# A per-sequence factor multiplied into a stored ratio by its last product, instead of into each tile where the ratio is used

**Trace summary.** How to read it: one execution, slowest core, us unless ns; L and a number is a source line. 1 busy time by engine, 2 the same in 40 slices (tenths; PEclk the granted TensorE clock), 3 DMA queues, 4 the chain that set the end, 5 groups by cost and what they waited for, 6 DMA issues and landing times.

```text
span 1207.3 us, 28009 instructions
## 1 busy us (share of the span) xinstructions
PE 972.0 (81%) x5998; PEld 791.2 (66%) x6017; DVE 788.7 (65%) x1632; ACT 694.4 (58%) x1196; POOL 626.0 (52%) x660
## 2 busy tenths in 40 slices
PE   4987788468887887766069999999898997888884
PEld 4987788434443443655058878888787886777773
DVE  6996999378888885665364564646556556555651
ACT  4989779767777775322064464545445455545641
POOL 2789798534444442477534544544544444444431
PEclk9999899889999998555579999999999999999997
DMA  6363632130000000111297567585866858867532
GB/s 205 115 209 110 220 96 71 34 116 18 17 26 17 17 18 18 71 44 44 56 332 194 108 144 208 100 217 116 213 125 175 201 124 228 198 145 190 119 53 35
DMA packets 107092, 143.33 MB, mean 119 GB/s; under 512 B 14848, under 2 KB 64384, under 8 KB 106912
## 3 DMA queue, kind: packets, MB, share of 16 engines
q1 hardware_dynamic: 86864, 98.88, 25.7%
q0 software_dynamic: 20176, 43.84, 19.1%
HBM read 112.22 MB, written 30.46 MB: 118 GB/s over the span
## 4 chain that ended last, share of the span: by engine, by line
PE 40%; issue 5%; DVEq 1%; DVE 1%; SPq 1%; DMA 1%; ACTq 1%; ACT 1%; POOL 0%; POOLq 0%
PE ps_e_gate L1501 4%; PE ps_rows_T L1492 4%; PE ps_e_out L1501 4%; PE ps_e_gate L1502 4%; PE ps_e_gate L1503 4%; PE ps_e_up L1501 4%; PE ps_e_up L1503 4%; PE ps_e_up L1502 4%; PE ps_e_out L1503 3%; PE ps_e_out L1502 3%; PE ps_hidden_T L1528 2%; PE ps_e_out L1505 1%; PE ps_e_out L1506 1%; DVEq L1328 1%; DMA e_stage_down<-in_L_ffn_Wd 1%
## 5 line engine op out<-in xcount | busy, mean ns | idle before, releaser
L1453 POOL DMA_INDIRECT out<-s_x,e_target x80 | 134.1, 1677 | 221.6 <-issue 148.1
L797 POOL TENSOR_TENSOR hidden_ln<-hidden,s_ln 128x512 f32<-128x512 f32 x64 | 89.9, 1406 | 130.4 <-DVE hidden L845 130.4
L1437 POOL DMA_INDIRECT s_x<-rows,e_index x81 | 94.3, 1165 | 75.4 <-POOL e_index L1434 75.4
L1501 PE MATMUL ps_e_gate<-e_gate_up_high,e_rows_T_high 128*128 x320 | 113.7, 355 | 0.0
L1595 ACT ACTIVATE s_x<-ps_e_out 128x512 f32<-128x512 f32 x80 | 47.3, 592 | 112.4 <-PE ps_e_out L1506 111.7
L1614 DVE TENSOR_TENSOR e_gate_up_low<-e_stage_gate_up,e_gate_up_high (+1 forms) x64 | 61.3, 958 | 61.0 <-ACT e_gate_up_high L1566 35.7
L1501 PE MATMUL ps_e_up<-e_gate_up_high,e_rows_T_high 128*128 x320 | 99.4, 311 | 0.2 <-DVE e_gate_up_low L1614 0.2
L1502 PE MATMUL ps_e_gate<-e_gate_up_low,e_rows_T_high 128*128 x320 | 99.5, 311 | 0.0
L1503 PE MATMUL ps_e_gate<-e_gate_up_high,e_rows_T_low 128*128 x320 | 99.4, 311 | 0.0
L1502 PE MATMUL ps_e_up<-e_gate_up_low,e_rows_T_high 128*128 x320 | 99.0, 309 | 0.0
L1503 PE MATMUL ps_e_up<-e_gate_up_high,e_rows_T_low 128*128 x320 | 98.9, 309 | 0.0
(11 more groups left out here) (219 smaller groups left out, 3188.7 us busy)
## 6 DMA issues: line engine op xcount, KB each, us to landing
e_stage_gate_up<-in_L_ffn_Wg SPq DMA_DIRECT2D x32, 384.0 KB, 5.6
e_stage_gate_up<-in_L_ffn_Wu SPq DMA_DIRECT2D x32, 384.0 KB, 6.8
s_x<-in_gate_T SPq DMA_DIRECT2D x16, 512.0 KB, 5.5
s_x<-in_up_T SPq DMA_DIRECT2D x16, 512.0 KB, 5.0
s_x<-in_down_T SPq DMA_DIRECT2D x16, 512.0 KB, 5.1
e_stage_down<-in_L_ffn_Wd SPq DMA_DIRECT2D x32, 256.0 KB, 2.9
e_stage_down<-in_L_ffn_Wd SPq DMA_DIRECT2D x64, 128.0 KB, 4.5
key<-in_side_T SPq DMA_DIRECT2D x16, 256.0 KB, 5.6
```

Of the source, the lines that this page charges most:

```text
L797: nc.gpsimd.tensor_tensor(hp[:, par, n * 512:(n + 1) * 512], h[:, n % 2, :], S["ln"][:, n * 512:(n + 1) * 512], ALU.mult).then_inc(hp_done, 1)
L1437: nc.gpsimd.indirect_dma_start(x[:, n, :], None, S["rows"], bass.IndirectOffsetOnAxis(idx[:, n:n + 1], 0), bounds_check=TOKENS + P - 1).th ...
L1453: nc.gpsimd.indirect_dma_start(S["out"], bass.IndirectOffsetOnAxis(to[:, n:n + 1], 0), y[:, n, :], None, bounds_check=TOKENS + P - 1, oob_ ...
L1501: nc.tensor.matmul(out, lhs_hi[:, at], rhs_hi(k), start=(k == 0), stop=False)
```

**Starting point.**

| what | value |
|---|---|
| time, median of 3 runs | 1207.49 us (1206.05 to 1211.04) |
| profiled execution, its own time | 1209.27 us |
| its span in the trace | 1207.3 us |
| TensorE busy | 972.0 us (81%) |
| VectorE busy | 788.7 us (65%) |
| ScalarE busy | 694.4 us (58%) |
| GpSimd busy | 626.0 us (52%) |
| feed-forward from 360 to 442 us: VectorE, ScalarE, TensorE, GpSimd busy | 68.51, 63.18, 70.02, 35.90 us |
| routing from 482 to 585 us: VectorE, ScalarE, TensorE, GpSimd busy | 63.15, 25.08, 63.52, 64.61 us |

**Computes.**

```python
def _bi_wkv(r, k, v, w, u, time_emb):
    tf = jax.nn.sigmoid(jnp.sum(time_emb, axis=-1))[:, None, None]
    decay = jnp.exp(-jnp.exp(w))[None, :] * (0.5 + 0.5 * tf[:, :, 0])
    ...                                   # forward and backward scans over time: nf, df, nb, db
    num = nf + nb - ekv + euk * v
    den = df + db - ek + euk
    base = jax.nn.sigmoid(r) * (num / jnp.maximum(den, 1e-08))
    return base * (0.8 + 0.2 * tf)

x = x + ffn0(_bi_wkv(x, side, side, L0_w, L0_u, cond), ...)
x = x + ffn1(_bi_wkv(x, side, side, L1_w, L1_u, cond), ...)
```

**Patch.** The factor `tfs` is multiplied into the ratio by the last product of the mix, as the scalar of a three-operand instruction. In feed-forward and in routing the gate is then one instruction instead of two, which writes `o` directly; the semaphore between the two in routing and its buffer are gone, and ScalarE's tanh waits for `mixed` instead of `gated`. `tfs` holds 4 columns instead of 16. The diff:

```diff
--- before.py
+++ after.py
@@ -142,9 +142,7 @@
             link(nc.vector.tensor_scalar(time[:], time[:], 0.5, 0.5, ALU.mult, ALU.add))
             link(nc.vector.tensor_scalar(half[:], time[:], 0.5, 0.5, ALU.mult, ALU.add))
 
-            for b in range(B):
-                nc.vector.tensor_scalar(S["tfs"][:, b * TT:(b + 1) * TT], time[:, b:b + 1].to_broadcast([P, TT]), 0.1, 0.4,
-                                        ALU.mult, ALU.add)
+            nc.vector.tensor_scalar(S["tfs"][:], time[:], 0.1, 0.4, ALU.mult, ALU.add)
             dve.wait_ge(decay0, 1)
             for b in range(B):
                 nc.vector.tensor_scalar(S["decay"][:, b * UNITS:(b + 1) * UNITS].rearrange("p (c l) -> p l c", l=LAYERS),
@@ -524,9 +522,10 @@
                 b, ct, l = at(u)
                 dve.wait_ge(refined, u + 1)
                 dve.wait_ge(num_summed, u + 1)
-                nc.vector.tensor_tensor(S["ratio"][l][:, b * TT:(b + 1) * TT, ct * P:(ct + 1) * P],
-                                        rden[:, l, :].rearrange("p (n c) -> p n c", n=TT),
-                                        ps_num[u % 4][:].rearrange("p (n c) -> p n c", n=TT), ALU.mult).then_inc(ratio, 1)
+                nc.vector.scalar_tensor_tensor(out=S["ratio"][l][:, b * TT:(b + 1) * TT, ct * P:(ct + 1) * P],
+                                               in0=rden[:, l, :].rearrange("p (n c) -> p n c", n=TT), scalar=S["tfs"][:, b:b + 1],
+                                               in1=ps_num[u % 4][:].rearrange("p (n c) -> p n c", n=TT),
+                                               op0=ALU.mult, op1=ALU.mult).then_inc(ratio, 1)
 
             def abs_part(m):
                 dve.wait_ge(piece_used, place[SUMS, m, PIECES - 1] + 1)
@@ -806,7 +805,7 @@
         def _(dve):
             for s in (scaled, q_done, h_done, bs_done, q2_done, x_done):
                 dve.sem_inc(s, LEAD)
-            FRONT, MID = 5, 5
+            FRONT, MID = 4, 5
 
             def link(base, n, ins):
                 ins.then_inc(chain, 1)
@@ -817,17 +816,16 @@
                 base = i * FRONT + (i - 1) * MID if not isinstance(i, int) or i else 0
                 dve.wait_ge(tanh, done(i + 1))
                 dve.wait_ge(q_done, done(i - 1))
-                link(base, 1, nc.vector.scalar_tensor_tensor(out=th[:], in0=th[:], scalar=1.0, in1=col(S["ratio"][0], i),
+                link(base, 1, nc.vector.scalar_tensor_tensor(out=o[:, par, :], in0=th[:], scalar=1.0, in1=col(S["ratio"][0], i),
                                                              op0=ALU.add, op1=ALU.mult))
-                link(base, 2, nc.vector.tensor_scalar(o[:, par, :], th[:], S["tfs"][:, bass.ds(i, 1)], None, ALU.mult))
 
             def front_amax(i, par):
                 base = i * FRONT + (i - 1) * MID if not isinstance(i, int) or i else 0
-                link(base, 3, nc.vector.tensor_reduce(fs[:, par, 0:1], o[:, par, :], AX.X, ALU.max, apply_absolute_value=True))
-                link(base, 4, nc.vector.tensor_scalar(fs[:, par, 1:2], fs[:, par, 0:1], EPS, None, ALU.max))
+                link(base, 2, nc.vector.tensor_reduce(fs[:, par, 0:1], o[:, par, :], AX.X, ALU.max, apply_absolute_value=True))
+                link(base, 3, nc.vector.tensor_scalar(fs[:, par, 1:2], fs[:, par, 0:1], EPS, None, ALU.max))
                 nc.vector.tensor_scalar(fs[:, par, 4:5], fs[:, par, 1:2], S["wscale"][:, 0:1], 1.0 / QP, ALU.mult, ALU.mult)
                 nc.vector.tensor_scalar(fs[:, par, 5:6], fs[:, par, 1:2], S["wscale"][:, 1:2], 1.0 / QP, ALU.mult, ALU.mult)
-                link(base, 5, nc.vector.reciprocal(fs[:, par, 2:3], fs[:, par, 1:2]))
+                link(base, 4, nc.vector.reciprocal(fs[:, par, 2:3], fs[:, par, 1:2]))
                 nc.vector.tensor_scalar(fs[:, par, 3:4], fs[:, par, 2:3], QP, None, ALU.mult).then_inc(scaled, 1)
 
             def front_quant(i, par):
@@ -914,7 +912,6 @@
         RANK = P * 4
         assert RANK == E * JT
         th = sb("r_tanh", [P, 2, C], F32)
-        t1 = sb("r_gated", [P, 2, C], F32)
         o = sb("r_mixed", [P, 2, C], F32)
         oT = sb("r_mixed_T", [P, 2, CT, P], F32)
         score = sb("score", [P, 2, E], F32)
@@ -958,7 +955,6 @@
         ps_tab = ctx.enter_context(nc.psum_tensor("ps_table", [P, 4 * P], F32))
 
         tanh = sem("r_tanh_done")
-        gated = sem("r_gated_done")
         mixed = sem("r_mixed_done")
         turned = sem("r_turned")
         oT_done = sem("r_T_done")
@@ -1056,7 +1052,7 @@
                 act.sem_inc(s, LEAD)
 
             def gate_tanh(i, par):
-                act.wait_ge(gated, done(i - 1))
+                act.wait_ge(mixed, done(i - 1))
                 nc.scalar.activation(th[:, par, :], col(S["x"], i), ACT.Tanh, scale=0.5).then_inc(tanh, 1)
 
             def turned_out(i, par):
@@ -1131,19 +1127,17 @@
         @block.vector
         def _(dve):
             v = nc.vector
-            for s in (gated, mixed, routed, placed):
+            for s in (mixed, routed, placed):
                 dve.sem_inc(s, LEAD)
             v.memset(before[:, 0, :], 0.0).then_inc(cleared, 1)
             dve.wait_ge(cleared, 1)
 
             def gate(i, par, ii):
                 dve.wait_ge(tanh, done(i + 1))
-                v.scalar_tensor_tensor(out=t1[:, par, :], in0=th[:, par, :], scalar=1.0, in1=col(S["ratio"][1], i),
-                                       op0=ALU.add, op1=ALU.mult).then_inc(gated, 1)
-                dve.wait_ge(gated, done(i + 1))
                 dve.wait_ge(turned, done(i - 1))
                 dve.wait_ge(stored[par], ii * 16 + 16)
-                v.tensor_scalar(o[:, par, :], t1[:, par, :], S["tfs"][:, bass.ds(i, 1)], None, ALU.mult).then_inc(mixed, 1)
+                v.scalar_tensor_tensor(out=o[:, par, :], in0=th[:, par, :], scalar=1.0, in1=col(S["ratio"][1], i),
+                                       op0=ALU.add, op1=ALU.mult).then_inc(mixed, 1)
 
             LINKS = 8
 
@@ -1694,7 +1688,7 @@
         keep(ctx, "tile_end", [1, 1], I32)
         keep(ctx, "iota_e", [P, E], F32)
         keep(ctx, "gate_wT", [P, CT, E], F32)
-        keep(ctx, "tfs", [P, TILES], F32)
+        keep(ctx, "tfs", [P, B], F32)
         with ExitStack() as front:
             keep(front, "ratio1", [P, TILES, C], F32)
             with ExitStack() as layer0:
```

**After the run.** The edit saved 0.89% of the run time.

The kernel after took 1197.67 us (median of 6 runs, 1195.12 to 1199.28), the kernel before 1208.14 us (median of 6 runs): a ratio of 0.9911, 95% interval 0.9894 to 0.9928. That is 10.5 us less. The profiled execution after took 1198.39 us, its span is 1196.7 us.

The account below looks back on a forecast made before the run. The prediction took VectorE to bound the mix, a ring of VectorE and ScalarE work feed-forward, and GpSimd's indirect stores routing. Its terms: +2.6 - 9.6 - 0.7 = -7.7 us, so 1199.8 us, range 1190 to 1206 us.

Parts of the forecast that it names:

- the 9.6 us forecast: Feed-forward: 0.6 us less per tile, 15 tiles, -9 us, and -0.6 us for the first tile ahead of the loop.
- the stage's sum: Feed-forward: 0.6 us per tile counted alike for 15 tiles, plus 0.6 us for the first tile.
- +2.6 us forecast: Mix: the ratio's three-operand product costs 0.09 us more for 32 units, nearly all on the path.
- -0.7 us forecast: Routing: GpSimd's indirect stores set the pace, so only the first tile's gate counts, -0.7 us.
- The rival: Feed-forward's quantization loses against GpSimd all its early start gains; the mix's dearer product leaves 1210 us; no separate chance given.
- The opposite case: Feed-forward: the wait for GpSimd vanishes with the product, the stage gives 21 us, about 1188 us; no chance given.

Follow-up runs that it names:

- the product in its slower form: The kernel before with feed-forward's product by the factor kept but written as a product of two tensors, the factor broadcast along the row: 1211.14 us, ratio 1.0029.
- layer 0's part alone: The kernel before with the factor multiplied into layer 0's ratio and feed-forward's gate one instruction; routing and layer 1's ratio as before: 1194.64 us, ratio 0.9894.

**Why the prediction was right, and where its terms were off.**

**The main cause.** The change made the kernel 10.5 us faster (ratio 0.9911) because feed-forward lost VectorE's product by the factor, once a tile, on the chain of VectorE and ScalarE work that sets the length of a tile. With only that layer's part of the change the kernel took 1194.64 us, ratio 0.9894, the whole gain. In the profiles feed-forward went from 245.1 to 232.3 us. The prediction saw VectorE idle for little more than 1 us of a tile of 13.9; its waits in the tile from 359.84 us on were 1.40 us (0.15 and 1.25), and with the short gaps between its own instructions it was idle for 2.3 us (busy 68.51 of 82 us). That the product stood on the path all the same shows in the sum of the next paragraph.

**A row of 1.26 us gave 0.58 us per tile.** The prediction read the 1.26 us of the product as mostly a wait for GpSimd's product of the hidden chunk, and said that the quantization behind it would take over that wait: 0.6 us per tile instead of 1.4, and a quantization of about 1.9 us. Measured were 0.58 us per tile (13.84 to 13.26) and 1.88 us for the quantization of one traced tile, 1755 ns on average. The sum closes in one tile. Between the gate's end and the quantization's start lay 1.56 us before (the product and two gaps) and 0.33 us after, a wait for ScalarE; that frees 1.23 us, the quantization took back 0.65, and 0.58 are left, as much as the tile got shorter. The wait was shown from both sides. With GpSimd's first product of each tile put behind the quantization, the kernel that keeps the product by the factor read 0.48 us for it and took 1195.51 us, as fast as the change itself, and the changed kernel read 1.23 us for the quantization and took 1187.04 us. In that order the change is worth 0.40 us per tile instead of 0.58.

**Feed-forward gave 12.8 us, not the 9.6 us forecast.** The step that was too small is the stage's sum, which took every tile of the kernel before for an undisturbed one. Four of its tiles took 14.69 to 14.88 us instead of about 13.85, 3.8 us in all (59.2 - 4 x 13.85), and in those stretches TensorE's granted clock read 0.88 or 0.89 instead of 1.00: in part of such a tile it was at the lower of its two levels, 1.2 GHz instead of 2.4. In each of those tiles TensorE had stood idle until the quantized row came: for 2.25 us, for instance, up to 308.64 us, and from 308.5 to 311.5 us the clock read 0.50. All ten long tiles of the seven profiles (four here, two with only the mix's product changed, four with the product in its slower form) look like this: the clock falls within 1.3 us of the end of such a wait, mostly behind it. But most tiles of these three kernels had a wait as long (2.15 to 2.20 us in undisturbed tiles of the kernel before) and no fall. In the kernel after the wait is 1.57 to 1.78 us, and the clock stayed at 1.00 from 272 to 432 us. It also stayed there in the three other kernels with short tiles (13.3 us or less on average): the one with layer 0's part alone and the two in which GpSimd's product was moved. That the shorter idle time keeps the clock up fits all seven profiles; it was not tried apart from the tile's length.

Without the 3.8 us feed-forward gave 9.0 us, near the 9.6 us forecast. Three of the 16 gates lie ahead of the first sum into `x`, and that stretch got 1.9 us shorter; the 13 tiles with a gate each gave 6.9 us beside the clock's part; the last two tiles, which have no gate in them, gave 0.3 us.

**The mix: +2.6 us forecast, at most 2.7 us measured, most likely less.** The three-operand product is dearer by 0.06 us (660 to 720 ns), not the 0.09 us taken from another instruction's row: 1.9 us for 32. The prediction put nearly all of it on the path, though VectorE waited 14.1 us for GpSimd ahead of these products in the kernel before. Alone it gave a ratio of 1.0007 (0.9992 to 1.0022), and in the profile the mix did not end later, 235.8 us against 236.2 us. Whether 1.9 us are paid or hidden stays open.

**Routing: -0.7 us forecast, -0.8 us in the profile.** The product taken out of each tile became a longer wait for the scatter of the lists, 14.1 us before and 17.4 us after. The stage is not bound by VectorE.

**Experts: no change forecast, +3.7 us in the two profiles.** Nothing in this stage was changed. In the seven profiles of the study, one for each kernel, it took 603.3 to 609.1 us. The kernel before alone varied from 1203.12 to 1211.81 us in 19 runs, so 3.7 us between two single profiles are within what one kernel's runs show. Two profiles are sound for feed-forward's 12.8 us, whose tiles repeat 13 times, and not for the experts' 3.7 us. The cause of these 3.7 us stays open: the experts took 605.1 us with layer 0's part alone, where routing is as before, but 608.2 us with GpSimd's product moved in the kernel before, where routing is as before too.

**Why the total came near.** The forecast of 7.7 us less is nearer to the 10.5 us measured than its terms were, and that is partly luck. Feed-forward gave 3.2 us more than forecast and the mix cost nothing that the profiles show, which makes 14.3 us less up to the experts; the experts' 3.7 us more, which no term foretold, brought it back to 10.6 us in the profiles.

**The rival.** The prediction's strongest way to the other side was that the quantization, started early, would lose against GpSimd all that it gained, 1210 us. It lost 0.65 of 1.23 us. The opposite case, the wait vanishing with the product (1188 us), did not come by the change alone; it came, at 1187 us, when GpSimd's product was moved as well.

**What to carry to other kernels.**

Compare an instruction's duration with the same shape elsewhere in the trace before taking it for work: 1.26 us here and 0.49 us in routing meant that 0.78 us were a wait for another engine, which passes to the next instruction that meets the same partner when the first is taken out. Where two engines collide, try moving the one with slack: one changed wait count on GpSimd gave as much as leaving a product out, and the two together gave 21 us. Look at the spread of a loop's tiles and at the granted clock beside them, not at one typical tile.

**What the runs showed of the hardware.**

- Three kinds of VectorE instruction that met a running GpSimd product of 128 x 512 waited for it and ended shortly behind it. For a product with a scalar column that was 0.28 us behind GpSimd's recorded end (0.49 us undisturbed), for a product of two tensors in SBUF 0.55 us (0.69), for the quantization of 2048 columns 1.08 us (1.23). The wait stands inside the recorded duration and not as idle time.
- GpSimd's product is longer too where VectorE's gate instruction began just ahead of it: 1.65 us, against 1.25 us each for the two that ran behind the quantization (2.50 us for two) and 1.27 us beside a row reduction.
- A row reduction of VectorE that began 0.28 us behind the start of a GpSimd product (368.02 and 367.74 us in the kernel before) kept its length of 0.68 us.
- Single dips of TensorE's clock inside a steady loop cost 0.8 to 1.0 us each in the kernel before. Each came at the end of an idle stretch of 2.2 us, and most idle stretches of that length had none.
